# GpSimd writes the first corrected limit of a head before the second

## The diff under test

After count 0 the two corrections change places: limit 0 is written first and raises its semaphore at once, limit 1 is written behind it and raises another semaphore. Before limit 2 is made from limit 1, GpSimd waits for that one.

```diff
+                    bases = {}
+
                     def correct(n, j):
 
                         t, r, h = n // H, n % NR, n % H
...
                         if j == 0:
-                            nc.gpsimd.tensor_scalar(limit[:, r, 1:2], at, step, next_limit[:, t % 2, 1, h:h + 1], ALU.mult, ALU.add)
                             nc.gpsimd.tensor_scalar(limit[:, r, 0:1], at, step, next_limit[:, t % 2, 0, h:h + 1], ALU.mult, ALU.add)\
                               .then_inc(s["limit_set"], 1)
+                            nc.gpsimd.tensor_scalar(limit[:, r, 1:2], at, step, next_limit[:, t % 2, 1, h:h + 1], ALU.mult, ALU.add)\
+                              .then_inc(s["pool_step"], 1)
+                            steps[0] += 1
+                            bases[n] = steps[0]
                         elif j == 1:
+                            pool.wait_ge(s["pool_step"], bases[n])
                             nc.gpsimd.tensor_scalar(limit[:, r, 2:3], at, step, limit[:, r, 1:2], ALU.mult, ALU.add)\
                               .then_inc(s["limit_set"], 1)
```

## The computation

```python
kk = max(1, math.ceil(EPS2 * N))          # 50 of N = 1024
vals, _ = jax.lax.top_k(attn, kk)
thresh = vals[..., -1:]
mask = (attn >= thresh).astype(attn.dtype)
masked = attn * mask
attn = masked / jnp.maximum(masked.sum(-1, keepdims=True), 1e-09)
out = jnp.einsum('bhij,bjhd->bihd', attn, v)
```

## The kernel as it stood

| | us |
|---|---|
| time, median of 3 runs | 4149.97 |
| the profiled execution's own time | 4149.56 |
| its span | 4147.8 |
| busy: TensorE / VectorE / ScalarE / GpSimd | 3176.8 / 3166.2 / 2606.4 / 1758.7 |
| limit 1 written, L1087, 512 times | 200.9 |
| ScalarE waits for limit 0, whole span | 83.6 in 105 times |
| the same, 110 to 260 us (tiles 0 and 1 of the first batch) | 22.3 in 23 times |

### Its profile

The page is one execution under the profiler, slowest core; times in us unless marked ns, Lnnn a source line. Parts: engine busy times, 40 slices in busy tenths (PEclk is TensorE's granted clock), DMA queues, the critical chain, the costliest instruction groups (busy, mean ns, idle before and its releaser), DMA issues. The chain is left out here.

```text
span 4147.8 us, 72696 instructions
## 1 busy us (share of the span) xinstructions
PE 3176.8 (77%) x23504; PEld 2501.4 (60%) x23504; DVE 3166.2 (76%) x8248; ACT 2606.4 (63%) x5852; POOL 1758.7 (42%) x4119
## 2 busy tenths in 40 slices
PE   2478887777767778887777888778876688877787
PEld 1356666566656666665655666656664566666666
DVE  5677889996468888989347788899925878899961
ACT  0566678765466667777346677677735667776751
POOL 2654444432455444343245544443324544544320
PEclk8567778767777777777767787777876687887787
DMA  3000000000000000000000000000000000000000
GB/s 112 1 1 4 4 4 4 1 3 5 4 4 2 4 4 4 4 3 1 6 4 4 4 4 2 4 4 3 3 7 4 1 4 4 4 3 2 3 3 3
DMA packets 23933, 25.07 MB, mean 6 GB/s; under 512 B 6278, under 2 KB 22679, under 8 KB 23450
## 3 DMA queue, kind: packets, MB, share of 16 engines
q1 hardware_dynamic: 13198, 12.11, 1.0%
q10 hardware_dynamic: 10252, 7.39, 0.6%
HBM read 15.30 MB, written 4.19 MB: 5 GB/s over the span
## 5 line engine op out<-in xcount | busy, mean ns | idle before, releaser
L940 ACT ACTIVATE signs<-scores,limit 128x384 bf16<-128x384 f32 (+7 forms) x1024 | 792.2, 774 | 162.9 <-POOL limit L1088 83.6
L1087 POOL TENSOR_SCALAR limit<-sums,step_size,next_limit 128x1 f32<-128x1 f32 x512 | 200.9, 392 | 1476.9 <-ACT signs L940 1475.4
L1266 DVE MAX8 tops<-rest 128x8 f32<-128x384 f32 (+7 forms) x1024 | 779.6, 761 | 36.4 <-DVE rest L1259 1.2
L948 ACT ACTIVATE probs<-ring 128x512 f32<-128x512 f32 (+3 forms) x768 | 376.2, 490 | 383.5 <-PE ring L699 354.6
L698 PE MATMUL ring<-qT,kT 128*128 128x128 bf16 x2304 | 411.1, 256 | 148.0 <-ACT oT L897 88.9
L940 ACT ACTIVATE signs<-scores,first_limit 128x512 bf16<-128x512 f32 (+7 forms) x512 | 396.8, 775 | 107.1 <-ACT probs L948 95.8
L1259 DVE SCALAR_TENSOR_TENSOR rest<-scores,limit 128x512 f32<-128x512 f32 (+7 forms) x512 | 420.6, 822 | 12.8 <-DVE X L1350 2.0
L1221 DVE TENSOR_SCALAR_CACHE_REDUCE scores<-sring 128x512 f32<-128x512 f32 (+3 forms) x768 | 399.6, 543 | 36.1 <-PE sring L672 35.3
L699 PE MATMUL ring<-identb,drop 128*128 128x128 bf16 x2304 | 411.0, 256 | 0.0
L698 PEld LDWEIGHTS ring<-qT,kT 128*128 128x128 bf16 x2304 | 272.4, 119 | 213.7 <-issue 146.2
L819 PE MATMUL ring<-xgT,w 128*128 128x128 f32 x2048 | 383.6, 312 | 2.8 <-ACT unsentT L897 2.6
(11 more groups left out here) (194 smaller groups left out, 7407.5 us busy)
## 6 DMA issues: line engine op xcount, KB each, us to landing
w<-in_W ACTq DMA_DIRECT2D x2, 2048.0 KB, 11.2
X<-in_x SPq DMA_DIRECT2D x32, 128.0 KB, 2.1
out<-X SPq DMA_DIRECT2D x32, 128.0 KB, 1.7
down_rows<-in_W_con ACTq DMA_DIRECT2D x1, 1024.0 KB, 6.1
up_rows<-in_W_expT SPq DMA_DIRECT2D x1, 1024.0 KB, 11.5
w_qkv<-in_WqkvT SPq DMA_DIRECT2D x1, 768.0 KB
down_tree<-in_down_tree ACTq DMA_DIRECT2D x1, 512.0 KB
up_tree<-in_up_tree SPq DMA_DIRECT2D x1, 512.0 KB
```

The lines of the kernel that those rows point to most:

```text
L940: nc.scalar.activation(signs[:, 0:width], scores[:, n % NS, 0:width], ACT.Sign, bias=at, scale=-1.0, accum_out=sums[:, n % NR, j:j + 1]).t ...
L948: nc.scalar.activation(probs[:, ex[0] % NP, 0:cw], ps[:, 0:cw], ACT.Exp, scale=1.0 / SCALE)\
L1266: nc.vector.max(tops[:, i:i + 8], left).then_inc(s["dve_step"], 1)
```

## Timing with the edit

Change in run time: -0.63%.

| | before | after |
|---|---|---|
| time, median, us | 4149.02 (4143.92 to 4153.09) | 4121.38 (4119.34 to 4126.64) |
| runs | 4 | 4 |
| ratio | | 0.9937 (95%: 0.9926 to 0.9949) |
| profiled execution, us | 4149.56 | 4119.34 |
| its span, us | 4147.8 | 4117.6 |

By the ratio the change takes 0.63%, 26 us, off the time. In the kernel after, limit 0 is written on line 1089, limit 1 on 1091 and limit 2 on 1097.

A forecast was written before the change was run, and what follows sets the result against it. The prediction took VectorE's selection and the TensorE passes, head after head, to bound the kernel. From ScalarE's ceiling of 26 us it took a sixth, 4 us, off the time before, giving 4146 us, range 4134 to 4157.

The forecast's parts named there:

- The one engine that can feel the change is ScalarE: ScalarE's third count of a slot needs limit 0; the change takes about 0.32 us out of the path to it.
- The ceiling worked out as 105 x 0.25 = 26 us: Most ScalarE can gain: 105 waits for limit 0, placed in tiles of 128 or 256 keys, 83.6 us in all.
- the added semaphore wait: GpSimd's wait before limit 2, on a semaphore raised long before; 0.10 us each as an upper bound.
- 13 us in the worst case: First two tiles of each batch, GpSimd's chain pacing: 128 x 0.10 = 13 us slower, ending at 4163 us.
- an earlier third count mostly ends in another wait: ScalarE, after its third count: limit 2 comes no earlier, and the selection needs far and limit 2 whole slots later.
- a sixth of the ceiling: Share of ScalarE's 26 us ceiling taken as the real gain: 4 us.
- In late tiles nothing is gained: Late tiles: another count fills the gap before ScalarE needs limit 0, so the gain is nothing.
- The one late slot that the prediction looked at: Limit 0 started at 1714.58 us and ended at 1714.92; ScalarE's next-but-one count began at 1715.48.

## Afterwards

### Why the prediction was wrong

The prediction was 4146 us with a range of 4134 to 4157; the kernel took 4121.38, 26 us less than before where 4 had been foreseen.

**The main cause.** Limit 0 stands ready one GpSimd operation, 0.32 us, earlier, and ScalarE's third count no longer waits behind limit 1. With limit 1 put first again, and all else of the change kept, the kernel took 0.9997 of the time before (0.9987 to 1.0006): the whole gain of 0.63% is the order. With limit 0 moved one operation later than before, by 512 more GpSimd operations, it took 38 us more than before. The 26 us come from two places: about 11 from the tiles of 128 and 256 keys, the rest from later ones, where the prediction had put nothing.

**Right in part: "The one engine that can feel the change is ScalarE", through its wait for limit 0.** That wait fell from 83.6 us in 105 times to 57.2 us in 28. But in late tiles the work of VectorE and GpSimd met otherwise too, and these tiles gained more than ScalarE's wait was worth. The ceiling worked out as 105 x 0.25 = 26 us equals the 26.4 us of wait that went; that is luck in part. No row gave the 0.25, and not all 105 waits lie in tiles of 128 and 256 keys, as the prediction read them: 77 do, with 72.9 us, and 28 with 10.7 us lie in longer tiles.

**Right: the added semaphore wait is cheap.** It was bounded by 0.10 us each, and 13 us in the worst case. The kernel with the old order and this wait kept showed no cost.

**Failed: "an earlier third count mostly ends in another wait", hence a sixth of the ceiling, 4 us.** No row stood behind that sixth. Some of it did end so: ScalarE's wait for limit 2 is new, but it comes to 2.7 us in 8 times. With limit 0 first in the tiles of 128 and 256 keys alone, the kernel gained about 11 us (ratio 0.9974), and in its traced execution these tiles themselves took 8.1 us less, where 17.9 us of wait had gone: about half arrived, not a sixth.

**Failed: "In late tiles nothing is gained".** With limit 0 first in the tiles of 640 to 896 keys alone, the kernel gained about 13 us (ratio 0.9968), although only some 5 us of wait for limit 0 lie there. The one late slot that the prediction looked at had GpSimd free, with limit 0 done 0.34 us after its start. In other slots of tiles of 896 keys VectorE's selection step holds GpSimd's second operation for 1.25 us, and ScalarE waited 0.46 us for it. That wait is not the main part either: with limit 0 first in that head of these tiles alone, the kernel gained about 2 us. What goes with the late gain, in three of four batches, is a meeting of VectorE and GpSimd in the tile of 896 keys that came out otherwise: a shift by 0.14 us let VectorE's 12 copies run in 1.70 us instead of 2.78, while GpSimd paid with 3.27 us instead of 0.73, off the path. In the traces of all ten kernels (before, after and eight others) the passages through this tile with long copies took 136.3 to 141.4 us, and those with short ones 134.6 to 135.7, but for two of 137.2. In the other batch the tile got 3.4 us shorter without it, with TensorE busy 4.1 us less. The short copies and the short tile go together in the traces; a kernel that changes this meeting alone was not run.

That the saved 26 us equal the removed 26 us of wait is therefore a coincidence of two parts: early tiles returned less than their wait, late tiles more.

**Open.** Which earlier shift sets the distance at which VectorE's copies and GpSimd meet, and how 1.1 us less of busy VectorE become 2.4 us of tile. How much of the late gain is TensorE's clock was not separated. The late gain does not add up by heads: limit 0 early in one head of three late tiles alone gave about 2 us, in all other heads of tiles 2 to 7 about 4, and together 15 to 18.

### What to carry to other kernels

When an engine writes two results back to back and another engine waits for one of them, write that one first: it then has one operation ahead of its release that a neighbour can hold up, and not two. Here each of the two is held at times: in the kernel after, the first took over 0.4 us in 91 of 512 times (longest 2.51 us) and the second in 76 (longest 2.81), where one alone takes 0.34; what holds the second is now waited for by nobody. A sum of waits removed is neither a ceiling nor a forecast: read the waits tile by tile, and look at several slots of a stage, since one slot with the engine free says nothing of the next. When parts of a change are tried alone, the sums need not close where small shifts decide which engine is held: here about 2 and 4 us apart, and 15 to 18 together.

### What the runs showed of the hardware that was not expected

- GpSimd's operation on 128x1, 0.34 us alone, took 1.25 us when VectorE's selection step of 1.18 us, which reads the scores as both of its inputs, began 0.06 us before it, and 2.81 us behind 12 copies of 1.70 us and the 1.00 us step after them. In the kernel after, 42 operations of GpSimd that write a limit began with over 0.34 us of a selection step still to run; each ended 0.13 to 0.22 us after that step. The Trainium skill, SBUF — State Buffer, section "Who interferes with whom", says that a VectorE instruction with two inputs in SBUF contends with a GpSimd instruction that reads it, and "Issue order, not op shape, decides who blocks." By that rule GpSimd, coming second, is the one held; the rows with the selection step agree.
- The reverse is not a full stop: where VectorE's 12 copies of 128x256 bf16 met GpSimd operations that kept their 0.73 us, the copies took 2.78 us in all instead of 1.70. Which engine paid went with the start: in the tile of 896 keys GpSimd's operation was held to 3.27 to 3.29 us in all 14 passages in which it began 0.06 to 0.08 us behind the copies, and kept its 0.7 us in all 24 in which it began 0.19 to 0.53 us behind them.
- TensorE at a granted 1.00 dropped to 0.50, the lower of its two levels (1.2 and 2.4 GHz), and back, a mean of 0.68 over 5.4 us of unbroken matmuls, when its pause ahead had been 1.47 us, and did not drop when it had been 1.10. Equal pauses did not give equal clocks: behind 1.47 to 1.50 us the same matmuls lost the clock in 6 of 14 passages. The Trainium skill, TensorE: Matmul & The Clock Gate, section "What's actually happening" of the part on the HAM clock gate, says that the clock is set by how busy the engine has been recently; these numbers show that the last pause alone does not decide it, and no run here shows what else made the difference.
